# A coupling layer in three products per block, and feed-forward products over four PSUM banks

## The chip, the cores and the metric

The kernel runs on all 8 cores of one Trainium2 chip. Each core takes 2 of the 16 sequences and works without the others. The metric is the device time of the slowest core, in microseconds (us).

## What is computed

Each sequence has 2048 tokens of width 1024. The output is x + attention(LN(x)) + ffn(LN(x)). Attention has 16 heads; the part that matters here is the feed-forward, three cycles of a small network whose scalar output mixes the state with its "twist":

```python
def _coupling_net(h, ...):
    h = _gelu(h @ w1 + b1)        # 1024 -> 1024
    h = _gelu(h @ w2 + b2)        # 1024 -> 512
    h = _gelu(h @ w3 + b3)        # 512 -> 256
    return sigmoid(h @ w4 + b4)   # 256 -> 1
def _twist(x):
    o_r, o_i, p_r, p_i = jnp.split(x, 4, axis=-1)
    return jnp.concatenate([p_r, -p_i, -o_r, o_i], axis=-1)
out = x
for _ in range(3):
    tf = _coupling_net(out, ...)
    coupling = 0.1 + adaptive_range * (0.7 * gf + 0.3 * tf - 0.5) * 2.0
    out = out + coupling * _twist(out)
```

Twisting twice gives the negative, so the state stays a combination of x and twist(x), with factors per token. The first layer is therefore needed only for u = x @ w1 and v = twist(x) @ w1; each cycle mixes u and v anew ("mix") before its GELU.

## The kernel before

One ordered list of stages (`order_of_work`) is built on the host, and each engine walks it in order, with semaphores between engines. Per sequence the kernel first computes attention (one pair of heads after another), then the feed-forward in 4 chunks (q) of 512 tokens. For a chunk, u and v are computed in 8 blocks of 128 features each (stages `u` and `vv`), 8 matmuls of 128x128 on 512 columns per block. Then come three cycles (it) of second layer (`f2`, 32 matmuls), third layer (`f3`, 2 x 4) and fourth layer (`f4b`, `f4t`); between cycles DVE mixes u and v in four parts (`mix`) and ScalarE applies the GELU. What a cycle needs is made in series, so TensorE is given independent work in between: u and v of the chunks ahead, and output projections `wo` of the token blocks behind. `u`, `vv`, `f2` and `f3` take turns in two PSUM banks, w0 and w1.

Of the kernel before, what the change touches and what calls it, by code (L numbers as in the profile page):

```python
# [17 lines left out]
NP = NH // 2  # L18
# [17 lines left out]
class Order:  # L36
    def __init__(self):
        self.stages = []
        self.uses = {}
        self.counts = {}  # L40
        self.index = {}
        self.place = {}
        self.w = 0
# [9 lines left out]
    def wbank(self):  # L53
        self.w += 1
        return f"w{self.w % 2}"

# [7 lines left out]
def order_of_work():  # L64
# [32 lines left out]
    def attention(s, lead, pace):  # L97
        turns, owed = [], []
        clock = {"pe": 0.0, "act": 0.0, "w0": 0.0, "w1": 0.0}
        ends = {-2: 0.0, -1: 0.0}  # L100

        def turn():
            o.add("otr", *turns.pop(0), bank=o.wbank())
            bank = f"w{o.w % 2}"
            clock["pe"] = max(clock["pe"], clock[bank]) + 0.45
            clock[bank] = clock["pe"] + 1.0

        def give(st):
            if st[0] in ("qk", "v"):
                if st[-1] == 0:  # L110
                    put(st)
                    bank = f"w{o.w % 2}"
                    clock["pe"] = max(clock["pe"], clock[bank])
                    clock["unit"] = bank
                else:
                    put(st)
                clock["pe"] += 0.22
                return
            put(st)
            if st[0] in ("qexp", "ln1p"):  # L120
                clock["act"] = max(clock["act"], clock["pe"] + 0.2) + 0.54
                if st[0] == "qexp":
                    clock[clock["unit"]] = clock["act"]
            elif st[0] == "vev":
                clock[clock["unit"]] = clock["pe"] + 1.2

        o.add("sa", *step_key(s, 0))
        for j in range(NP):
# [34 lines left out]
            if j == NP - 1:  # L163
                side.setdefault(0, []).extend([("ld_w1", s), ("ld_wo", s), ("ld_gw1", s)])
                side.setdefault(40, []).append(("negw", s))
                for n in range(32):
                    side.setdefault(26 + 28 * n // 32, []).append(("gc1", s, n))
            total, given, pos, held = sum(st[0] in ("qk", "v") for st in fills), 0, 0, []
            marks = [(-1, 0)] + (pace if j == 0 else []) + [(59, total)]
            for i in range(64):  # L170
                n = j * 64 + i
                clock["pe"] = max(clock["pe"], ends[n - 2] + 0.15) + 0.22
                o.add("sb", *step_key(s, n))
                clock["act"] = max(clock["act"], clock["pe"] + 0.3) + 0.925
                ends[n] = clock["act"]
                if n + 1 < NP * 64:
                    clock["pe"] += 0.22
                    o.add("sa", *step_key(s, n + 1))
                if n >= 2:
                    owed.append(n - 2)  # L180
                    if (n - 2) % 8:
                        while owed:
                            pv(s, owed.pop(0), turns)
                            clock["pe"] += 0.24
# [15 lines left out]
                while pos < len(fills):  # L200
# [11 lines left out]
                    else:  # L212
                        give(st)
# [12 lines left out]
    for s in range(BATCH):  # L226
# [61 lines left out]
        def unit(kind, q, ob):  # L288
            o.add(kind, s, q, ob, bank=o.wbank())

# [17 lines left out]

        def fill(units):
            for kind, *key in units:  # L310
                if kind == "wo":
                    tb, h = key
                    while h == 0 and tb - 2 in due:
                        flush()
                    o.add("wo", s, tb, h, bank=f"s{tb % 2}" if h == 0 else None)
                    if h:
                        due.append(tb)
                else:
                    unit(kind, *key)
# [7 lines left out]
        def norm_out(tb):  # L327
            if s == 0:
                o.add("lntr", 1, tb, bank=f"s{tb % 2}")

        def wo(tb):
            return [("wo", tb, 0), ("wo", tb, 1)]

        def vu(kind, q, lo=0, hi=CK):
            return [(kind, q, ob) for ob in range(lo, hi)]

        for ob in range(CK):
            unit("u", 0, ob)
            if ob == 1:
                o.add("otr", s, NP - 1, 1, bank=o.wbank())  # L340
            if ob == 4:
                o.add("gca", s)

        for q in range(NCH):


            pool = [vu("vv", 0) + vu("u", 1) + vu("vv", 1, 0, 4), vu("vv", 1, 4) + vu("u", 2) + vu("vv", 2, 0, 2),
                    vu("vv", 2, 2) + vu("u", 3), vu("vv", 3)][q]

            def take(n):  # L350
                got, pool[:] = pool[:n], pool[n:]
                return got

            b = 4 * q - 4
            a0, b0, c0, m0 = take(2), take(2), take(1), take(4)
            if q == 0:
                e0, a1, b1, c1, m1, e1, a2, b2 = take(2), take(1), take(1), take(1), take(4), take(2), [], []
            elif q < 3:
                e0, a1, b1, c1, m1, e1, a2, b2 = wo(b), wo(b + 1)[:1], wo(b + 1)[1:], take(1), take(4), wo(b + 2), wo(b + 3)[:1], wo(b + 3)[1:]
            elif s:  # L360
                e0, a1, b1, c1, m1, e1, a2, b2 = wo(b), wo(b + 1)[:1], wo(b + 1)[1:], [], wo(b + 2) + wo(b + 3), wo(b + 4), wo(b + 5)[:1], wo(b + 5)[1:]
            else:
                e0, a1, b1, c1, m1, e1, a2, b2 = wo(b), wo(b + 1)[:1], wo(b + 1)[1:], [], wo(b + 2), [], wo(b + 3)[:1], wo(b + 3)[1:]
            phases = ((a0, b0, c0, m0, e0), (a1, b1, c1, m1, e1), (a2, b2, take(len(pool)), [], []))
            for it in range(3):
                fa, fb, fc, fm, fe = phases[it]
                for ob in range(4):
                    o.add("f2", s, q, it, ob, bank=o.wbank())
                if q == 0 and it == 0:
                    o.add("gc2", s, bank="pv1")  # L370
                    o.add("gcb", s)
                fill(fa)
                flush()
                o.add("f3", s, q, it, 0, bank=o.wbank())
                fill(fb)
# [3 lines left out]
                o.add("f3", s, q, it, 1, bank=o.wbank())  # L379
                if q == 0 and it == 0:  # L380
                    o.add("gc3", s, bank="pv1")
                    o.add("gcc", s)
                fill(fc)
                flush(q == 3)
                if it < 2:
                    o.add("f4b", s, q, it, bank="pv0")
                o.add("f4t", s, q, it, bank="pv1")
                if it < 2:

                    for g in range(4):  # L390
                        fill(fm[g + 1:g + 2] if it and g else fm[0:2] if it else fm[g:g + 1])
                        o.add("mix", s, q, it + 1, g)
                    fill(fe)
# [4 lines left out]
                else:  # L398
                    norm_out(4 * q + 3)
                    flush(q == 3)  # L400
        for tb in range(14 if s else 12, TB):
            fill(wo(tb))
# [6 lines left out]
def build_program():  # L409
# [89 lines left out]
    def halves(n):  # L499
# [9 lines left out]
             "tz_done cb_done tzt_done ct_done mix_step mix_done mixg_done al_step negw_done coef_step coef_done y_done twist_done").split()  # L509
# [4 lines left out]
    def pw(bank):  # L514
        return ps_w[int(bank[1])]

    def pe_program(pe):
        def free(bank, n):
            if n > 1:
                pe.wait_ge(sem[f"{bank}_free"], n - 1)  # L520

        pe.wait_ge(sem["ident_ld"], 16)
        for kind, key in o.stages:
# [102 lines left out]
            elif kind == "gc2":  # L626
# [3 lines left out]
                pe.wait_ge(sem["exp_done"], STEPS * (s + 1))  # L630
                free(bank, n)
                for ob in range(2):
                    for k in range(4):
                        mm = pe.matmul(ps_pv[1][:, ob:ob + 1], gw2t[:, k * 256 + ob * 128:k * 256 + (ob + 1) * 128], hg1[:, k:k + 1],
                                       start=(k == 0), stop=(k == 3))
                mm.then_inc(sem["pv1_full"], 1)
            elif kind == "gc3":
                (s,) = key
                bank, n = at(kind, *key)
                free(bank, n)  # L640
                for k in range(2):
                    mm = pe.matmul(ps_pv[1][:, 0:1], gw3r[:, k * 128:(k + 1) * 128], hg2[:, k:k + 1], start=(k == 0), stop=(k == 1))
                mm.then_inc(sem["pv1_full"], 1)
            elif kind in ("u", "vv"):
                s, q, ob = key
                bank, n = at(kind, *key)
                if q == 0 and ob == 0:
                    pe.wait_ge(sem["w1_ld"], 16 * (s + 1)) if kind == "u" else pe.wait_ge(sem["negw_done"], s + 1)
                free(bank, n)
                for k in range(CK):  # L650

                    t = k if kind == "u" else (k + 4) % CK
                    if kind == "vv" and 2 <= t < 6:
                        lhs = nw1[:, (t - 2) * DM + ob * 128:(t - 2) * DM + (ob + 1) * 128]
                    else:
                        lhs = w1t[:, t * DM + ob * 128:t * DM + (ob + 1) * 128]
                    mm = pe.matmul(pw(bank)[:], lhs, xn[:, k * S + q * QT:k * S + (q + 1) * QT], start=(k == 0), stop=(k == CK - 1))  # L657
                mm.then_inc(sem[f"{bank}_full"], 1)
            elif kind == "f2":
# [4 lines left out]
                free(bank, n)  # L664
                for k in range(CK):
                    if ob == 0 and it and k in (0, 4, 6):
                        pe.wait_ge(sem["mixg_done"], 2 * nth("mix", s, q, it, max(1, k // 2)))
                    if ob == 0 and it == 0 and k in (0, CK - 1):
                        for kk in ((CK - 3, CK - 2) if k == 0 else (k,)):
                            hb, hn = at("u", s, q, kk)  # L670
# [4 lines left out]
            elif kind == "f3":  # L675
# [6 lines left out]
                free(bank, n)  # L682
# [4 lines left out]
            elif kind in ("f4b", "f4t"):  # L687
# [5 lines left out]
                free(bank, n)  # L693
                if kind == "f4b":
                    for k in range(2):
                        mm = pe.matmul(ps_pv[0][:], w4r[:, k * 128:(k + 1) * 128], h3[:, k * QT:(k + 1) * QT], start=(k == 0), stop=(k == 1))
                else:
                    for b in range(4):
                        for k in range(2):
                            mm = pe.matmul(ps_pv[1][:, b:b + 1], h3[:, k * QT + b * 128:k * QT + (b + 1) * 128], w4r[:, k * 128:k * 128 + 1],  # L700
# [28 lines left out]
    def act_program(act):  # L729
# [6 lines left out]
        for kind, key in o.stages:  # L736
# [65 lines left out]
            elif kind == "gcb":  # L802
                (s,) = key
                act.wait_ge(sem["pv1_full"], at("gc2", s)[1])
                act.activation(hg2[:, 0:1], ps_pv[1][:, 0:1], AF.Gelu, bias=sm[:, C_GB2:C_GB2 + 1], scale=1.0)
                act.activation(hg2[:, 1:2], ps_pv[1][:, 1:2], AF.Gelu, bias=sm[:, C_GB2 + 1:C_GB2 + 2], scale=1.0).then_inc(sem["pv1_free"], 1)
            elif kind == "gcc":
                (s,) = key
                act.wait_ge(sem["pv1_full"], at("gc3", s)[1])
# [472 lines left out]
```

## Time and profile before

| | |
|---|---|
| time, median of 3 runs | 1887.66 us (1884.1 to 2053.81) |
| the profiled execution: its time, its span | 1885.23 us, 1883.7 us |
| TensorE busy | 1703.0 us (90%), 16692 matmuls |
| ScalarE busy | 1476.6 us (78%) |
| DVE busy | 790.3 us (42%) |
| granted TensorE clock, mean of each core | 0.981 to 0.984 |
| chain that ended last, by engine | PE 62%, ACT 18%, issue 9%, DVE 9%, DMA 2% |

The chain is followed back from the last instruction to what released each step. "Issue" is time in which an engine waited for nothing that the profile shows. In the page's slices of the whole span the feed-forward stages are the stretches where ScalarE falls to 4 to 7 tenths (about slices 14 to 20 and 34 to 39):

```profile
## 2 busy tenths in 40 slices
PE   4799999999999998999768999999999999899985
...
DVE  7434355454331044455553344344333212354453
ACT  5789999999999756555537999999999994455543
...
PEclk9899999999999999999989999999999999999997
```

### The profile page before, as it was taken

How to read it: one execution, taken by the hardware profiler on the slowest of the kernel's cores; microseconds unless marked ns; L12 is line 12 of the kernel's file. 1: busy time of each engine (PE TensorE's matmuls, PEld its weight loads, DVE VectorE, ACT ScalarE, POOL GpSimd, SP SyncE). 2: the span in 40 equal slices, each digit the busy share in tenths (PEclk: the TensorE clock that was granted, in tenths of full speed). 3: DMA queues.
4: the chain of work that ended last, by engine and by line, in shares of the span. 5: the costliest groups of instructions: out<-in, count | busy, mean ns of one | idle time of the engine just before them, and what ended most of it. 6: DMA issues, size and time to landing. Idle time of an engine off the chain costs nothing.

```text
span 1883.7 us, 46169 instructions; the slowest of 8 cores (1878.8 to 1883.7 us)
## 1 busy us (share of the span) xinstructions
PE 1703.0 (90%) x16692; PEld 989.7 (53%) x16692; DVE 790.3 (42%) x1410; ACT 1476.6 (78%) x2112; POOL 14.9 (1%) x34
## 2 busy tenths in 40 slices
PE   4799999999999998999768999999999999899985
PEld 3556666666666543444335666666666664343432
DVE  7434355454331044455553344344333212354453
ACT  5789999999999756555537999999999994455543
POOL 0000000000000000000000000000000000000000
PEclk9899999999999999999989999999999999999997
DMA  8211112111009001322521100100100440011212
GB/s 241 32 18 19 19 35 52 41 35 52 2 2 191 1 23 46 111 68 82 143 89 19 19 2 19 19 2 19 19 2 2 94 88 1 1 45 57 79 57 101
DMA packets 21238, 91.76 MB, mean 49 GB/s; under 512 B 2592, under 2 KB 2848, under 8 KB 20000
## 3 DMA queue, kind: packets, MB, share of 16 engines
q1 hardware_dynamic: 17280, 65.07, 10.6%
q0 software_dynamic: 3744, 23.73, 7.5%
q8 instruction: 148, 2.42, 0.5%
q14 instruction: 66, 0.54, 0.1%
HBM read 95.73 MB, written 16.78 MB: 60 GB/s over the span
## 4 chain that ended last, share of the span: by engine, by line
PE 62%; ACT 18%; issue 9%; DVE 9%; DMA 2%; ACTq 0%; DVEq 0%; SPq 0%
PE ring L577 18%; PE ps_pv L597 9%; PE ps_w L559 9%; PE ps_w L672 8%; ACT pt L791 8%; PE ps_w L657 6%; PE ps_w L545 4%; PE ring L714 3%; ACT mag L778 2%; PE ps_w L684 2%; ACT pt L793 1%; ACT pt L794 1%; DVE yt L1111 1%; ACT etmp L768 1%; DMA out<-yt 1%
## 5 line engine op out<-in xcount | busy, mean ns | idle before, releaser
L791 ACT ACTIVATE pt<-ring 128x1024 bf16<-128x1024 f32 x819 | 809.5, 1047 | 25.7 <-PE ring L577 20.2
L577 PE MATMUL ring<-qe,ke 128*128 128x512 bf16 x2048 | 612.5, 379 | 58.3 <-ACT pt L791 20.5
L597 PEld LDWEIGHTS ps_pv<-V,pt 128*128 128x128 bf16 x8192 | 364.7, 97 | 185.1 <-issue 21.4
L597 PE MATMUL ps_pv<-V,pt 128*128 128x65 bf16 x8192 | 394.3, 193 | 4.8 <-DVE V L944 2.0
L559 PE MATMUL ps_w<-xn,wqk 128*128 128x512 bf16 x1024 | 318.8, 385 | 7.9 <-DVE V L944 3.4
L577 PEld LDWEIGHTS ring<-qe,ke 128*128 128x128 bf16 x2048 | 191.6, 99 | 216.9 <-issue 122.9
L833 ACT ACTIVATE h<-ps_w,sm 128x512 bf16<-128x512 f32 x144 | 98.6, 687 | 171.5 <-PE ps_w L672 94.2
L964 DVE RECIPROCAL rec<-ps_pv 128x4 f32<-128x4 f32 x128 | 23.3, 182 | 472.8 <-PE ps_pv L597 472.8
L657 PE MATMUL ps_w<-xn,w1t 128*128 128x512 bf16 x768 | 181.6, 379 | 11.7 <-ACT ub L818 8.3
L545 PE MATMUL ps_w<-wqk,xn 128*128 128x128 bf16 x2048 | 163.2, 221 | 0.5
L793 ACT ACTIVATE pt<-ring 128x512 bf16<-128x512 f32 x205 | 125.9, 614 | 11.9 <-PE ring L577 10.3
L545 PEld LDWEIGHTS ps_w<-wqk,xn 128*128 128x128 bf16 x2048 | 125.9, 99 | 17.0 <-issue 1.6
L714 PE MATMUL ring<-woT,ai 128*128 128x512 bf16 x512 | 119.9, 386 | 16.4 <-DVE yt L1120 16.4
L794 ACT ACTIVATE pt<-ring 128x512 bf16<-128x512 f32 x205 | 127.3, 621 | 0.0
L657 PEld LDWEIGHTS ps_w<-xn,w1t 128*128 128x128 bf16 x768 | 73.4, 97 | 102.3 <-issue 18.0
L672 PE MATMUL ps_w<-h1B,w2t 128*128 128x512 bf16 x384 | 89.8, 387 | 14.9 <-ACT h1B L826 13.0
L559 PEld LDWEIGHTS ps_w<-xn,wqk 128*128 128x128 bf16 x1024 | 80.0, 99 | 37.3 <-issue 15.2
L672 PE MATMUL ps_w<-h1A,w2t 128*128 128x512 bf16 x384 | 87.4, 384 | 9.1 <-ACT h1A L826 7.2
L714 PEld LDWEIGHTS ring<-woT,ai 128*128 128x128 bf16 x512 | 50.3, 99 | 78.5 <-issue 21.2
L778 ACT ACTIVATE mag<-etmp 128x512 bf16<-128x512 f32 x128 | 83.0, 649 | 10.1 <-DVE qe L957 7.6
L768 ACT ACTIVATE etmp<-ps_w 128x512 f32<-128x512 f32 x128 | 77.0, 601 | 13.9 <-PE ps_w L559 13.6
L979 DVE COPY ai<-ps_w 128x1024 bf16<-128x1024 bf16 x32 | 22.1, 691 | 124.5 <-PE ps_w L611 124.5
(132 smaller groups left out, 1485.4 us busy)
## 6 DMA issues: line engine op xcount, KB each, us to landing
ut<-x SPq DMA_DIRECT2D x32, 512.0 KB, 3.8
xt<-x SPq DMA_DIRECT2D x32, 512.0 KB, 4.1
out<-yt SPq DMA_DIRECT2D x32, 512.0 KB, 3.3
wqk<-wqk POOLq DMA_DIRECT2D x16, 768.0 KB, 7.8
lx<-x SPq DMA_DIRECT2D x16, 512.0 KB, 7.3
w1t<-cnw POOLq DMA_DIRECT2D x2, 2048.0 KB, 22.5
woT<-wo POOLq DMA_DIRECT2D x2, 2048.0 KB, 43.7
gw<-gcw SPq DMA_DIRECT2D x2, 2048.0 KB, 23.2
```

The lines of the kernel that those rows point to most:

```text
L545: mm = pe.matmul(pw(bank)[:, b * 128:(b + 1) * 128], xn[:, c * S + tb * 128:c * S + (tb + 1) * 128], wqk[j % 2][:, (2 * CK + c) * 128:(2 * ...
L559: mm = pe.matmul(pw(bank)[:], wqk[j % 2][:, (w * CK + c) * 128:(w * CK + c + 1) * 128], xn[:, c * S + ch * 512:c * S + (ch + 1) * 512], st ...
L577: mm = pe.matmul(ring[:, bank * 512:(bank + 1) * 512], ke[j % 2][hh][:, blk * 128:(blk + 1) * 128], qe[j % 2][hh][:, qc * 512:(qc + 1) * 5 ...
L597: mm = pe.matmul(ps_pv[0][:, t * (D + 1):(t + 1) * (D + 1)], pt[n % 4][:, (4 * half + t) * 128:(4 * half + t + 1) * 128], V[j % 2][:, at_v ...
L657: mm = pe.matmul(pw(bank)[:], lhs, xn[:, k * S + q * QT:k * S + (q + 1) * QT], start=(k == 0), stop=(k == CK - 1))
L672: mm = pe.matmul(pw(bank)[:], w2t[:, k * 512 + ob * 128:k * 512 + (ob + 1) * 128], h1[q % 2][:, k * QT:(k + 1) * QT], start=(k == 0), stop ...
L714: mm = pe.matmul(ps_s[tb % 2][:, h * 512:(h + 1) * 512], ai[c][:, tb * 128:(tb + 1) * 128], woT[:, c * DM + h * 512:c * DM + (h + 1) * 512 ...
L778: act.activation(mag[half % 2][:, to:to + 512], etmp[:, e:e + 512], AF.Ln, bias=1.0, scale=1.0).then_inc(sem["ln1p_done"], 1)
L791: act.activation(pt[n % 4][:], ring[:, b0 * 512:b0 * 512 + 1024], AF.Exp, bias=-8.0, scale=0.125).then_inc(sem["exp_done"], 1)
L793: act.activation(pt[n % 4][:, 0:512], ring[:, b0 * 512:b0 * 512 + 512], AF.Exp, bias=-8.0, scale=0.125)
L794: act.activation(pt[n % 4][:, 512:1024], ring[:, 0:512], AF.Exp, bias=-8.0, scale=0.125).then_inc(sem["exp_done"], 1)
L833: act.activation(dst[:, ob * QT:(ob + 1) * QT], pw(bank)[:], AF.Gelu, bias=sm[:, off + ob:off + ob + 1], scale=1.0).then_inc(sem[f"{bank}_ ...
```

## The change

The first layer uses the shared products of Gauss. With the state in halves a (features 0 to 511) and p (512 to 1023), and w1 in the matching row blocks, four half products (u from a and p, v from a and p) become three: `vv`, with weights `nw1` made of differences of w1's blocks, on the untouched first half of x; `k1`, with w1's first four blocks on x's halves added or subtracted (`xs`, done by DVE in place); `ue`, with changed second blocks of w1 on x's second half. u = k1 + ue is summed in one PSUM bank; v = vv + k1 is added by DVE between `k1` and `ue`. Each of the three has 4 matmuls per block.

```diff
+        def uu(q):
+            got = [("k1", q, 0)]
+            for ob in range(1, CK):
+                got += [("k1", q, ob), ("ue", q, ob - 1)]
+            return got + [("ue", q, CK - 1)]
...
-            elif kind in ("u", "vv"):
...
-                for k in range(CK):
+            elif kind == "vv":
...
+                for k in range(4):
+                    mm = pe.matmul(pw(bank)[:], nw1[:, k * DM + ob * 128:k * DM + (ob + 1) * 128],
+                                   xn[:, k * S + q * QT:k * S + (q + 1) * QT], start=(k == 0), stop=(k == 3))
...
+            elif kind == "k1":
...
+                for k in range(4):
+                    if ob == 0 and k in (0, 2):
+                        pe.wait_ge(sem["xs_done"], 2 * nth("xs", s, q) - (k == 0))
+                    mm = pe.matmul(pw(bank)[:], w1t[:, k * DM + ob * 128:k * DM + (ob + 1) * 128],
+                                   xn[:, k * S + q * QT:k * S + (q + 1) * QT], start=(k == 0), stop=(k == 3))
+                mm.then_inc(sem["k1_done"], 1)
+            elif kind == "ue":
...
+                pe.wait_ge(sem["vadd_done"], nth("k1", *key))
+                for k in range(4, CK):
+                    mm = pe.matmul(pw(bank)[:], w1t[:, k * DM + ob * 128:k * DM + (ob + 1) * 128],
+                                   xn[:, k * S + q * QT:k * S + (q + 1) * QT], start=False, stop=(k == CK - 1), skip_group_check=True)
```

On DVE, four stages make the weights in the last pair of heads of the attention, `xs` changes x, and each block of v gets an addition more:

```diff
+            elif kind == "xs":
...
+                v.tensor_add(x3[:, 0:2, :], x3[:, 0:2, :], x3[:, 4:6, :]).then_inc(sem["xs_done"], 1)
+                v.tensor_sub(x3[:, 2:4, :], x3[:, 2:4, :], x3[:, 6:8, :]).then_inc(sem["xs_done"], 1)
+            elif kind == "k1":
...
+                v_ = vt_[q % 2][:, ob * QT:(ob + 1) * QT]
+                v.tensor_add(v_, pw(bank)[:], v_).then_inc(sem["vadd_done"], 1)
             elif kind == "negw":
...
+                    op = v.scalar_tensor_tensor(nw1[:, 0:2 * DM], w1t[:, 0:2 * DM], -1.0, w1t[:, 4 * DM:6 * DM], ALU.mult, ALU.subtract)
...
+                    op = v.tensor_sub(nw1[:, 2 * DM:4 * DM], w1t[:, 6 * DM:8 * DM], w1t[:, 2 * DM:4 * DM])
...
+                    op = v.tensor_sub(w1t[:, 4 * DM:6 * DM], w1t[:, 4 * DM:6 * DM], w1t[:, 0:2 * DM])
...
+                    op = v.tensor_add(w1t[:, 6 * DM:8 * DM], w1t[:, 6 * DM:8 * DM], w1t[:, 2 * DM:4 * DM])
```

All products of the feed-forward but `wo` turn through four banks, a bank that holds an unfinished u being passed over. The two that are new to them held attention's outputs (pv0) and the fifth part of the score ring (pv1):

```diff
+    def bank4(self, banks=("w0", "pv0", "w1", "pv1")):
+        while True:
+            self.r += 1
+            bank = ("w0", "pv0", "w1", "pv1")[self.r % 4]
+            if bank in banks and bank not in self.held:
+                return bank
```

The independent work is handed out anew. A unit of `vv`, `k1` or `ue` weighs 1 (4 matmuls), half an output projection weighs 2 (8 matmuls), and each gap of a chunk takes its share of the chunk's pool; output projections are spread over the chunks differently:

```diff
-            pool = [vu("vv", 0) + vu("u", 1) + vu("vv", 1, 0, 4), vu("vv", 1, 4) + vu("u", 2) + vu("vv", 2, 0, 2),
-                    vu("vv", 2, 2) + vu("u", 3), vu("vv", 3)][q]
...
+        fill([("xs", 0)] + vv(1, 0, 2) + uu(0))
+        SHARE = ((3, 2, 2, (2, 2, 2, 2), 4), (2, 2, 2, (3, 2, 2, 1), 4), (1, 1, 3, (), 0))
         for q in range(NCH):
+            pool = [vv(1, 2) + [("xs", 1)] + uu(1) + vv(2, 0, 4),
+                    merge(vv(2, 4) + [("xs", 2)] + uu(2) + vv(3, 0, 4), wo(0, 2)),
+                    merge(vv(3, 4) + [("xs", 3)] + uu(3), wo(2, 5)),
+                    wo(5, 14 if s else 12)][q]
...
             for it in range(3):
                 for ob in range(4):
-                    o.add("f2", s, q, it, ob, bank=o.wbank())
+                    o.add("f2", s, q, it, ob, bank=o.bank4())
...
-                fill(fa)
+                take(fa)
```

## Rows read from the trace of the kernel before

**Rows 1.** Chain of waits, 700 to 935 us: start us, us, engine and line.

```profile
721.01 6.92 PE ps_w L672 x32
...
737.10 1.73 PE ps_w L657 x8
...
794.61 6.91 PE ps_w L672 x32
...
867.12 6.91 PE ps_w L672 x32
...
926.89 3.61 PE ps_w L672 x16
```

**Rows 2.** Chain of waits, 1740 to 1884 us.

```profile
1756.15 0.43 PE ps_pv L696 x2
...
1768.97 0.71 ACT h1A L826
```

**Rows 3.** Instructions by line, 700 to 935 us: busy us, mean ns, idle before.

```profile
L1062 DVE CAST vb<-ps_w 128x512 bf16<-128x512 f32 x16 | 10.9, 688 | 18.6 <-PE ps_w L657 18.5
```

More of the change, by code:

```diff
@@ L42, in __init__ @@
         self.place = {}
-        self.w = 0
+        self.w = self.r = 0
+        self.held = []
     def add(self, kind, *key, bank=None):
@@ L98, in attention @@
         turns, owed = [], []
-        clock = {"pe": 0.0, "act": 0.0, "w0": 0.0, "w1": 0.0}
-        ends = {-2: 0.0, -1: 0.0}
         def turn():
             o.add("otr", *turns.pop(0), bank=o.wbank())
[L104 to L125, printed above, removed]
         o.add("sa", *step_key(s, 0))
@@ L164, in attention @@
                 side.setdefault(0, []).extend([("ld_w1", s), ("ld_wo", s), ("ld_gw1", s)])
-                side.setdefault(40, []).append(("negw", s))
+                for r, i in enumerate((35, 43, 51, 53)):
+                    side.setdefault(i, []).append(("negw", s, r))
                 for n in range(32):
@@ L212, in attention @@
                     else:
-                        give(st)
+                        put(st)
                 while held and i % 8 not in (7, 0):
@@ L307, in flush, with one @@
                         o.add("ldx", s, tb + 2, bank=f"x{tb % 2}")
-        def fill(units):
[L310 to L319, printed above, removed]
+        def one(kind, *key):
+            if kind == "wo":
+                tb, h = key
+                while h == 0 and tb - 2 in due:
+                    flush()
+                o.add("wo", s, tb, h, bank=f"s{tb % 2}" if h == 0 else None)
+                if h:
+                    due.append(tb)
+            elif kind == "xs":
+                o.add("xs", s, *key)
+            elif kind == "ue":
+                o.add("ue", s, *key)
+                o.held.remove(o.at("k1", s, *key)[0])
+            else:
+                bank = o.bank4()
+                o.add(kind, s, *key, bank=bank)
+                if kind == "k1":
+                    o.held.append(bank)
+        WEIGHT = {"vv": 1, "k1": 1, "ue": 1, "xs": 0, "wo": 2}
+        def fill(units):
+            for st in units:
+                one(*st)
         def norm(tb):
@@ L328, in norm_out, with wo @@
             if s == 0:
+                if pool and pool[0][0] == "wo" and pool[0][2] == 1:
+                    one(*pool.pop(0))
+                while any(t % 2 == tb % 2 for t in due):
+                    flush()
                 o.add("lntr", 1, tb, bank=f"s{tb % 2}")
[L331 to L335, printed above, removed]
+        def wo(lo, hi):
+            return [("wo", tb, h) for tb in range(lo, hi) for h in range(2)]
@@ new lines, in vv, with merge @@
+        def vv(q, lo=0, hi=CK):
+            return [("vv", q, ob) for ob in range(lo, hi)]
+        def uu(q):
[3 more added lines that the diff above has]
+            return got + [("ue", q, CK - 1)]
+        def merge(a, b):
+            wa, wb = sum(WEIGHT[st[0]] for st in a), sum(WEIGHT[st[0]] for st in b)
+            got, na, nb = [], 0, 0
+            a, b = list(a), list(b)
+            while a or b:
+                if b and (not a or (nb + 1) * wa <= na * wb):
+                    got.append(b.pop(0))
+                    nb += 2
+                else:
+                    got.append(a.pop(0))
+                    na += WEIGHT[got[-1][0]]
+            return got
@@ L337, in order_of_work @@
         for ob in range(CK):
-            unit("u", 0, ob)
+            one("vv", 0, ob)
             if ob == 1:
-                o.add("otr", s, NP - 1, 1, bank=o.wbank())
+                o.add("otr", s, NP - 1, 1, bank=o.bank4(("w0", "w1")))
             if ob == 4:
                 o.add("gca", s)
+        fill([("xs", 0)] + vv(1, 0, 2) + uu(0))
+        SHARE = ((3, 2, 2, (2, 2, 2, 2), 4), (2, 2, 2, (3, 2, 2, 1), 4), (1, 1, 3, (), 0))
         for q in range(NCH):
-            pool = [vu("vv", 0) + vu("u", 1) + vu("vv", 1, 0, 4), vu("vv", 1, 4) + vu("u", 2) + vu("vv", 2, 0, 2),
-                    vu("vv", 2, 2) + vu("u", 3), vu("vv", 3)][q]
@@ L350, in take @@
[L350 to L363, printed above, removed]
@@ L364, in order_of_work @@
-            phases = ((a0, b0, c0, m0, e0), (a1, b1, c1, m1, e1), (a2, b2, take(len(pool)), [], []))
+            pool = [vv(1, 2) + [("xs", 1)] + uu(1) + vv(2, 0, 4),
+                    merge(vv(2, 4) + [("xs", 2)] + uu(2) + vv(3, 0, 4), wo(0, 2)),
+                    merge(vv(3, 4) + [("xs", 3)] + uu(3), wo(2, 5)),
+                    wo(5, 14 if s else 12)][q]
+            total = sum(WEIGHT[st[0]] for st in pool)
+            parts = sum(sum(x if isinstance(x, tuple) else (x,)) for ph in SHARE for x in ph)
@@ L365, in order_of_work, with take @@
+            asked, taken = [0], [0]
+            def take(share):
+                asked[0] += share
+                got = []
+                while pool and taken[0] + WEIGHT[pool[0][0]] / 2 <= asked[0] * total / parts:
+                    got.append(pool.pop(0))
+                    taken[0] += WEIGHT[got[-1][0]]
+                    one(*got[-1])
             for it in range(3):
-                fa, fb, fc, fm, fe = phases[it]
+                fa, fb, fc, fm, fe = SHARE[it]
                 for ob in range(4):
-                    o.add("f2", s, q, it, ob, bank=o.wbank())
+                    o.add("f2", s, q, it, ob, bank=o.bank4())
@@ L369, in order_of_work @@
                 if q == 0 and it == 0:
-                    o.add("gc2", s, bank="pv1")
+                    o.add("gc2", s, bank=o.bank4())
                     o.add("gcb", s)
-                fill(fa)
+                take(fa)
                 flush()
-                o.add("f3", s, q, it, 0, bank=o.wbank())
-                fill(fb)
+                o.add("f3", s, q, it, 0, bank=o.bank4())
+                take(fb)
                 if it:
@@ L378, in order_of_work @@
                     norm(4 * q + 2 * it - 1)
-                o.add("f3", s, q, it, 1, bank=o.wbank())
+                o.add("f3", s, q, it, 1, bank=o.bank4())
                 if q == 0 and it == 0:
-                    o.add("gc3", s, bank="pv1")
+                    o.add("gc3", s, bank=o.bank4())
                     o.add("gcc", s)
-                fill(fc)
+                take(fc)
                 flush(q == 3)
                 if it < 2:
-                    o.add("f4b", s, q, it, bank="pv0")
-                o.add("f4t", s, q, it, bank="pv1")
+                    o.add("f4b", s, q, it, bank=o.bank4())
+                o.add("f4t", s, q, it, bank=o.bank4())
                 if it < 2:
                     for g in range(4):
-                        fill(fm[g + 1:g + 2] if it and g else fm[0:2] if it else fm[g:g + 1])
+                        take(fm[g])
                         o.add("mix", s, q, it + 1, g)
-                    fill(fe)
+                    take(fe)
                     if it:
@@ L398, in order_of_work @@
                 else:
+                    fill(pool)
+                    pool.clear()
                     norm_out(4 * q + 3)
@@ L401, in order_of_work @@
         for tb in range(14 if s else 12, TB):
-            fill(wo(tb))
+            fill(wo(tb, tb + 1))
             flush()
@@ L514, in pw @@
     def pw(bank):
-        return ps_w[int(bank[1])]
+        return {"w0": ps_w[0], "w1": ps_w[1], "pv0": ps_pv[0], "pv1": ps_pv[1]}[bank]
     def pe_program(pe):
@@ L520, in free, with free_ffn @@
                 pe.wait_ge(sem[f"{bank}_free"], n - 1)
+        ring_taken = set()
+        def free_ffn(s, bank, n):
+            if bank == "pv1" and s not in ring_taken:
+                ring_taken.add(s)
+                pe.wait_ge(sem["exp_done"], STEPS * (s + 1))
+            free(bank, n)
         pe.wait_ge(sem["ident_ld"], 16)
@@ L647, in pe_program @@
                 if q == 0 and ob == 0:
-                    pe.wait_ge(sem["w1_ld"], 16 * (s + 1)) if kind == "u" else pe.wait_ge(sem["negw_done"], s + 1)
-                free(bank, n)
-                for k in range(CK):
[L652 to L657, printed above, removed]
+                    pe.wait_ge(sem["negw_done"], 4 * s + 2)
+                free_ffn(s, bank, n)
+                for k in range(4):
+                    mm = pe.matmul(pw(bank)[:], nw1[:, k * DM + ob * 128:k * DM + (ob + 1) * 128],
+                                   xn[:, k * S + q * QT:k * S + (q + 1) * QT], start=(k == 0), stop=(k == 3))
+                mm.then_inc(sem[f"{bank}_full"], 1)
+            elif kind == "k1":
+                s, q, ob = key
+                bank, n = at(kind, *key)
+                if q == 0 and ob == 0:
+                    pe.wait_ge(sem["w1_ld"], 16 * (s + 1))
+                free_ffn(s, bank, n)
+                for k in range(4):
[4 more added lines that the diff above has]
+                mm.then_inc(sem["k1_done"], 1)
+            elif kind == "ue":
+                s, q, ob = key
+                bank, n = at("k1", *key)
+                if q == 0 and ob == 0:
+                    pe.wait_ge(sem["negw_done"], 4 * (s + 1))
+                pe.wait_ge(sem["vadd_done"], nth("k1", *key))
+                for k in range(4, CK):
+                    mm = pe.matmul(pw(bank)[:], w1t[:, k * DM + ob * 128:k * DM + (ob + 1) * 128],
+                                   xn[:, k * S + q * QT:k * S + (q + 1) * QT], start=False, stop=(k == CK - 1), skip_group_check=True)
                 mm.then_inc(sem[f"{bank}_full"], 1)
@@ L663, in pe_program @@
                     pe.wait_ge(sem["w2_ld"], 16 * (s + 1))
-                free(bank, n)
+                free_ffn(s, bank, n)
                 for k in range(CK):
@@ L681, in pe_program @@
                         pe.wait_ge(sem[f"{hb}_free"], hn)
-                free(bank, n)
+                free_ffn(s, bank, n)
                 for k in range(4):
@@ L803, in act_program @@
                 (s,) = key
-                act.wait_ge(sem["pv1_full"], at("gc2", s)[1])
-                act.activation(hg2[:, 0:1], ps_pv[1][:, 0:1], AF.Gelu, bias=sm[:, C_GB2:C_GB2 + 1], scale=1.0)
-                act.activation(hg2[:, 1:2], ps_pv[1][:, 1:2], AF.Gelu, bias=sm[:, C_GB2 + 1:C_GB2 + 2], scale=1.0).then_inc(sem["pv1_free"], 1)
+                bank, n = at("gc2", s)
+                act.wait_ge(sem[f"{bank}_full"], n)
+                act.activation(hg2[:, 0:1], pw(bank)[:, 0:1], AF.Gelu, bias=sm[:, C_GB2:C_GB2 + 1], scale=1.0)
+                act.activation(hg2[:, 1:2], pw(bank)[:, 1:2], AF.Gelu, bias=sm[:, C_GB2 + 1:C_GB2 + 2], scale=1.0).then_inc(sem[f"{bank}_free"], 1)
             elif kind == "gcc":
                 (s,) = key
-                act.wait_ge(sem["pv1_full"], at("gc3", s)[1])
+                bank, n = at("gc3", s)
+                act.wait_ge(sem[f"{bank}_full"], n)
                 if s:
                     act.wait_ge(sem["cA_done"], s)
-                act.activation(tgf[:], ps_pv[1][:, 0:1], AF.Tanh, bias=gtmp[:, 0:1], scale=0.5).then_inc(sem["pv1_free"], 1)
-            elif kind == "u":
+                act.activation(tgf[:], pw(bank)[:, 0:1], AF.Tanh, bias=gtmp[:, 0:1], scale=0.5).then_inc(sem[f"{bank}_free"], 1)
+            elif kind == "ue":
                 s, q, ob = key
-                bank, n = at(kind, *key)
+                bank, n = at("k1", *key)
                 act.wait_ge(sem[f"{bank}_full"], n)
@@ L993, in dve_program @@
                 v.wait_ge(sem["cB_done"], 1)
-                v.wait_ge(sem["pv1_free"], at("gc3", s)[1])
+                bank, n = at("gc3", s)
+                v.wait_ge(sem[f"{bank}_free"], n)
                 v.tensor_scalar(cA[:], tgf[:], 0.7, None, ALU.mult).then_inc(sem["gtmp_done"], 1)
@@ L1004, in dve_program @@
                 v.wait_ge(sem["cA_done"], s + 1)
-                v.wait_ge(sem["pv0_free"], n)
+                v.wait_ge(sem[f"{bank}_free"], n)
                 k = nth(kind, *key)
@@ L1062, in dve_program @@
                 v.tensor_copy(vt_[q % 2][:, ob * QT:(ob + 1) * QT], pw(bank)[:]).then_inc(sem[f"{bank}_free"], 1)
-            elif kind == "negw":
-                (s,) = key
-                v.wait_ge(sem["w1_ld"], 16 * (s + 1))
-                if s:
-                    b, k = at("vv", s - 1, NCH - 1, CK - 1)
-                    v.wait_ge(sem[f"{b}_full"], k)
-                else:
-                    v.wait_ge(sem["lnorm_done"], TB)
-                v.tensor_scalar(nw1[:], w1t[:, 2 * DM:6 * DM], -1.0, None, ALU.mult).then_inc(sem["negw_done"], 1)
+            elif kind == "xs":
+                s, q = key
+                x3 = xn[:].rearrange("p (c t) -> p c t", c=CK)[:, :, q * QT:(q + 1) * QT]
+                b, k = at("vv", s, q, CK - 1)
+                v.wait_ge(sem[f"{b}_full"], k)
+                v.tensor_add(x3[:, 0:2, :], x3[:, 0:2, :], x3[:, 4:6, :]).then_inc(sem["xs_done"], 1)
+                v.tensor_sub(x3[:, 2:4, :], x3[:, 2:4, :], x3[:, 6:8, :]).then_inc(sem["xs_done"], 1)
+            elif kind == "k1":
+                s, q, ob = key
+                bank, n = at(kind, *key)
+                b, k = at("vv", s, q, ob)
+                v.wait_ge(sem[f"{b}_free"], k)
+                v.wait_ge(sem["k1_done"], nth(kind, *key))
+                v_ = vt_[q % 2][:, ob * QT:(ob + 1) * QT]
+                v.tensor_add(v_, pw(bank)[:], v_).then_inc(sem["vadd_done"], 1)
+            elif kind == "negw":
+                s, r = key
+                if r == 0:
+                    v.wait_ge(sem["w1_ld"], 16 * (s + 1))
+                    if s:
+                        b, k = at("k1", s - 1, NCH - 1, CK - 1)
+                        v.wait_ge(sem[f"{b}_full"], k)
+                    else:
+                        v.wait_ge(sem["lnorm_done"], TB)
+                    op = v.scalar_tensor_tensor(nw1[:, 0:2 * DM], w1t[:, 0:2 * DM], -1.0, w1t[:, 4 * DM:6 * DM], ALU.mult, ALU.subtract)
+                elif r == 1:
+                    op = v.tensor_sub(nw1[:, 2 * DM:4 * DM], w1t[:, 6 * DM:8 * DM], w1t[:, 2 * DM:4 * DM])
+                elif r == 2:
+                    v.wait_ge(sem["negw_done"], 4 * s + 1)
+                    op = v.tensor_sub(w1t[:, 4 * DM:6 * DM], w1t[:, 4 * DM:6 * DM], w1t[:, 0:2 * DM])
+                else:
+                    v.wait_ge(sem["negw_done"], 4 * s + 2)
+                    op = v.tensor_add(w1t[:, 6 * DM:8 * DM], w1t[:, 6 * DM:8 * DM], w1t[:, 2 * DM:4 * DM])
+                op.then_inc(sem["negw_done"], 1)
@@ L1083, in dve_program @@
                 if it == 1:
-                    for ob in (2 * g, 2 * g + 1):
-                        b, k = at("vv", s, q, ob)
-                        v.wait_ge(sem[f"{b}_free"], k)
+                    v.wait_ge(sem["vadd_done"], nth("k1", s, q, 2 * g + 1))
                     c_ = cb[0][:].unsqueeze(1).broadcast_to([128, 2, QT])
@@ L1132, in pool_program @@
                 elif s:
-                    b, n = at("vv", s - 1, NCH - 1, CK - 1)
+                    b, n = at("k1", s - 1, NCH - 1, CK - 1)
                     pool.wait_ge(sem[f"{b}_full"], n)
```

42 lines of the change are left out of this document (17 added, 25 removed).

## The prediction

> Between the attention stages the feed-forward stage is bound by TensorE, but only while it has independent products to put between the dependent ones. Eight matmuls of 512 columns take 1.73 us and a second layer (32) 6.92 us [rows 1], so 0.216 us each. The first coupling layer had 2 x 8 x 8 matmuls per chunk of 512 tokens; it gets 96 for 128, so over 8 chunks 256 matmuls go: 55.3 us of TensorE.
>
> Not all of it can come off. A chunk now runs 72.5 to 73.6 us from second layer to second layer (721.01, 794.61, 867.12) [rows 1]; its matmuls alone (312 x 0.216 = 67.4 us) with about 4 us of transposes and fourth-layer work fill that. In a chunk there are two stretches where TensorE depends on others: from the fourth layer's product at 1756.15 to the last mixed GELU's end at 1769.68 it is 13.5 us [rows 2], and the same between the first and second cycle, some 2 us less. The fillers for them shrink: 26 units of four matmuls (22.5 us) in the first chunk, 32 (27.6 us) in the two after it, in place of 34.6 and more. The last chunk before had 27.6 us of fillers and took from 867.12 to about 936, after the half layer at 926.89 [rows 1]: 69 us for 58 us of work. So I expect 60 to 66 us per middle chunk, with 4 to 8 us of TensorE idle, and little gained in the last chunks, which take over output projections and their waits.
>
> DVE gets 64 additions from PSUM at about 0.69 us, as the cast now costs [rows 3], and each stands in a chain of product, addition, second product. Four banks in place of two should keep these short units from waiting; I give that nothing of its own. Sum: 55.3 off, some 14 us back as idle time in the mixing stretches (about 2 us in each of 8 chunks, less one), gives 41: 1847 us.
>
> It would not be faster than 2% if the additions and the fewer fillers lengthen each mixing stretch by 2 us more than this; 16 stretches give 32 us back and 1879 us. A schedule that hides all would reach 1832.
>
> I predict 1847 us, 1826 to 1868; chances: faster by over 2% 0.55, within 2% 0.41, slower 0.04.

## The result, and the profile after

The changed kernel is 0.4% slower: ratio of its times to those of the kernel before 1.0038, 95% interval 1.0021 to 1.0054. The medians of 20 runs each are 1895.55 and 1885.39 us; the profiled execution took 1889.49 us, its span is 1888.0 us. Against about 1885 us of the kernel before, the ratio means some 7 us more.

The ratio leaves out the slow executions, three of the changed kernel and one of the kernel before. Of the other 17 of the changed kernel, eight have one or two pairs of cores with a lower mean clock (0.956 to 0.965; all other pairs 0.970 to 0.979) and took 1894 to 1902 us. The nine without such a pair took 1884 to 1891 us, the 19 of the kernel before 1884 to 1890. So most of the 7 us comes from these eight; what lowers the clock of a pair, and whether the change makes it more frequent, was not tested. The time is that of the slowest core, so one such pair sets it. Differences are therefore also given by the middle core: the median span over all cores of all executions that a ratio takes. It is 1882.2 us for the changed kernel and 1881.4 us for the kernel before, 0.8 us more.

The page of after (busy time of each engine, and three rows of the 40 slices):

```profile
PE 1674.6 (89%) x16436; PEld 966.8 (51%) x16436; DVE 849.3 (45%) x1496; ACT 1477.3 (78%) x2112; POOL 14.9 (1%) x34
...
PE   4799999999999978888768999999999998889875
...
DVE  7434355454431355454563344344333225354464
ACT  5789999999999555545547999999999984555553
...
PEclk9999999999999999998989999999999999999997
```

256 matmuls are gone (16692 to 16436) and DVE has 59 us more. TensorE's attention slices are the same. What was lost lies in the feed-forward slices, where TensorE's nines became eights. The mean granted clock, 0.981 to 0.984 on the cores before, is 0.970 to 0.976 after.

The next table is worked out from the starts of TensorE's matmuls: from the stage's first matmul over the first second-layer matmul of each chunk to the last output projection; medians of the 8 cores, us, for the two sequences. "Work" is each matmul's spacing at full clock (0.216 us for 512 columns), "half clock" what matmuls took more because the clock was low, "idle" the rest.

| part | before | after |
|---|---|---|
| lead (ahead of chunk 0's cycles) | 16.0 / 16.1 | 24.2 / 25.8 |
| chunk 0 | 73.5 / 74.3 | 68.1 / 68.2 |
| chunk 1 | 73.6 / 72.9 | 72.0 / 68.7 |
| chunk 2 | 72.5 / 70.5 | 72.2 / 70.1 |
| chunk 3 and the last projections | 87.0 / 91.2 | 84.2 / 95.7 |
| whole stage | 322.7 / 325.0 | 320.8 / 328.5 |
| of it work | 282.7 / 275.6 | 255.1 / 247.9 |
| half clock | 3.6 / 6.0 | 8.0 / 15.3 |
| idle | 37.4 / 43.4 | 58.5 / 65.3 |

TensorE's work fell by 55.3 us, as counted; idle time rose by 43 us and the low clock took 14 us more. Both stages together are 1.6 us longer, which fits the 0.8 us of the middle core. Chunks 1 and 2 lost 10 us of work each and are only 0.3 to 4.2 us shorter.

How a chunk spends this is seen in its second mixing stretch. TensorE in chunk 1 of the kernel before, core 1 (timeline: start, us, line, operation, and in brackets the idle time before it and what ended it), where [rows 2] answers to the same stretch of a later chunk:

```profile
765.25 0.59 PE L696 MATMUL ps_pv<-h,w4r 128*128 128x512 bf16 x2
...
772.79 3.62 PE L714 MATMUL ring<-woT,ai 128*128 128x512 bf16 x16
776.25 0.61 PE L531 MATMUL ring<-ident,xnb 128*128 128x128 bf16 x8
776.69 1.03 PE L672 MATMUL ps_w<-h1B,w2t 128*128 128x512 bf16 x4
778.28 0.59 PE L672 MATMUL ps_w<-h1B,w2t 128*128 128x512 bf16 x2 [0.56 <-ACT h1B L826]
780.28 2.32 PE L672 MATMUL ps_w<-h1B,w2t 128*128 128x512 bf16 x10 [1.41 <-ACT h1B L826]
783.45 3.61 PE L672 MATMUL ps_w<-h1B,w2t 128*128 128x512 bf16 x16 [0.85 <-ACT h L833]
```

And after, core 1, the same stretch:

```profile
762.62 0.59 PE L735 MATMUL ps_w<-h,w4r 128*128 128x512 bf16 x2 [0.17 <-issue]
...
769.37 1.02 PE L695 MATMUL ring<-xn,w1t 128*128 128x512 bf16 x4 [0.84 <-DVE va L1119]
771.96 1.02 PE L695 MATMUL ps_w<-xn,w1t 128*128 128x512 bf16 x4 [1.57 <-DVE va L1119]
772.83 1.03 PE L673 MATMUL ps_pv<-xn,nw 128*128 128x512 bf16 x4
773.69 1.89 PE L753 MATMUL ring<-woT,ai 128*128 128x512 bf16 x8
777.70 0.61 PE L554 MATMUL ring<-ident,xnb 128*128 128x128 bf16 x8 [2.12 <-DVE yt L1185]
778.14 1.89 PE L711 MATMUL ps_w<-h1B,w2t 128*128 128x512 bf16 x8
...
781.59 1.89 PE L711 MATMUL ps_w<-h1B,w2t 128*128 128x512 bf16 x8
```

Before, the fourth layer's product starts at 765.25 and the second layer's last 16 matmuls at 783.45, 18.2 us later; after, from 762.62 to 781.59 (the third block of 8) it is 19.0 us. TensorE has less to do in between and waits three times. DVE's order in that stretch of after says why (timeline, core 1):

```profile
766.53 0.69 DVE L1165 TENSOR_TENSOR ub<-ub,alb 128x1024 bf16<-128x1024 bf16 x1
...
767.93 0.69 DVE L1168 TENSOR_TENSOR ub<-ub,vb 128x1024 bf16<-128x1024 bf16 x1
768.54 0.68 DVE L1119 TENSOR_TENSOR va<-ring,va 128x512 bf16<-128x512 f32 x1
769.14 0.68 DVE L1165 TENSOR_TENSOR ub<-ub,alb 128x1024 bf16<-128x1024 bf16 x1
769.74 0.68 DVE L1166 TENSOR_TENSOR vb<-vb,cb 128x1024 bf16<-128x1024 bf16 x1
770.52 0.69 DVE L1168 TENSOR_TENSOR ub<-ub,vb 128x1024 bf16<-128x1024 bf16 x1
771.13 0.68 DVE L1119 TENSOR_TENSOR va<-ps_w,va 128x512 bf16<-128x512 f32 x1
...
775.12 0.69 DVE L1168 TENSOR_TENSOR ub<-ub,vb 128x1024 bf16<-128x1024 bf16 x1
775.73 0.68 DVE L1104 CAST vb<-ps_pv 128x512 bf16<-128x512 f32 x1
776.34 1.22 DVE L1185 TENSOR_TENSOR yt<-ring,yt 128x1024 f32<-128x1024 f32 x1
```

DVE has hardly a pause from 764.5 to 777.5 us, the cb and alb operations ahead of these rows included. The additions (L1119) stand between the mixing operations: `ue` waits until the addition's turn comes, and the mixing behind it waits for the addition. At the end the transposes of the next sequence's norm (L554) wait for a ring bank that the output addition L1185 gives free, which is queued behind all four mixes; on core 1, three such waits take 8.9 us in the first sequence's stage.

The kernel before was not free of this. In its stretch two casts of v (L1062) stood between the mixing operations (timeline, core 1):

```profile
769.43 0.69 DVE L1100 TENSOR_TENSOR ub<-ub,alb 128x1024 bf16<-128x1024 bf16 x1
...
771.43 0.68 DVE L1062 CAST va<-ps_w 128x512 bf16<-128x512 f32 x1
...
774.03 0.68 DVE L1062 CAST va<-ps_w 128x512 bf16<-128x512 f32 x1
...
778.01 0.69 DVE L1103 TENSOR_TENSOR ub<-ub,vb 128x1024 bf16<-128x1024 bf16 x1
```

So the mixing lasts 9.3 us in both, and what this stretch is longer by comes from the wait for the ring bank: the second layer began 3.4 us ahead of the end of the last mixed GELU before (776.69 and 780.13), and after it begins 0.6 us behind (778.14 and 777.53). Over all 16 mixing stretches, from `cb` to the last mixing operation (worked out from DVE's rows, median of the cores), DVE has 24 casts in between before, and 12 casts and 35 additions after; the stretches sum up to 151.4 us before and 167.8 us after.

### The profile page after: what moved, and what is told of

The parts are those of the page before. It is cut to its first block, busy times and chain, and to the rows that moved or that the text cites. A ratio compares the mean times of both kernels' runs of the same rounds, so it can differ in the third digit from the quotient of the medians.

```text
span 1888.0 us, 45933 instructions; the slowest of 8 cores (1877.9 to 1888.0 us)
## 1 busy us (share of the span) xinstructions
PE 1674.6 (89%) x16436; PEld 966.8 (51%) x16436; DVE 849.3 (45%) x1496; ACT 1477.3 (78%) x2112; POOL 14.9 (1%) x34
## 4 chain that ended last, share of the span: by engine, by line
PE 61%; ACT 18%; issue 9%; DVE 9%; DMA 2%; ACTq 1%; DVEq 0%; SPq 0%
PE ring L600 18%; PE ps_pv L620 9%; PE ps_w L582 9%; ACT pt L830 8%; PE ps_w L568 4%; PE ps_w L711 4%; PE ring L753 3%; ACT mag L817 2%; PE ps_pv L711 2%; PE ring L711 2%; ACT pt L832 1%; ACT pt L833 1%; PE ps_w L673 1%; PE ps_w L723 1%; PE ps_w L685 1%
## 5 line engine op out<-in xcount | busy, mean ns | idle before, releaser
L830 ACT ACTIVATE pt<-ring 128x1024 bf16<-128x1024 f32 x819 | 809.5, 1047 | 25.0 <-PE ring L600 19.4
L1005 DVE RECIPROCAL rec<-ps_pv 128x4 f32<-128x4 f32 x128 | 23.3, 182 | 474.0 <-PE ps_pv L620 474.0
L753 PE MATMUL ring<-woT,ai 128*128 128x512 bf16 x512 | 129.8, 407 | 21.9 <-DVE yt L1185 21.9
L874 ACT ACTIVATE h<-ps_w,sm 128x512 bf16<-128x512 f32 x74 | 50.7, 688 | 68.3 <-PE ps_w L711 39.7
L997 DVE TENSOR_TENSOR qe<-mag,Tc 64x1024 bf16<-64x1024 bf16 x64 | 43.8, 685 | 51.2 <-ACT mag L817 50.7
L1015 DVE TENSOR_TENSOR att<-ps_pv,rec 128x256 bf16<-128x256 f32 x128 | 54.4, 425 | 14.2 <-DVE rec L1005 1.2
L1176 DVE SCALAR_TENSOR_TENSOR yt<-xt,cf_br,yt 128x256 f32<-128x256 f32 x64 | 30.8, 482 | 65.2 <-ACT yt L900 65.2
L554 PE MATMUL ring<-ident,xnb 128*128 128x128 bf16 x256 | 23.8, 248 | 39.6 <-DVE xnb L977 31.4
```

Of the source, the lines that this page charges most:

```text
L753: mm = pe.matmul(ps_s[tb % 2][:, h * 512:(h + 1) * 512], ai[c][:, tb * 128:(tb + 1) * 128], woT[:, c * DM + h * 512:c * DM + (h + 1) * 512 ...
L830: act.activation(pt[n % 4][:], ring[:, b0 * 512:b0 * 512 + 1024], AF.Exp, bias=-8.0, scale=0.125).then_inc(sem["exp_done"], 1)
L1015: v.tensor_mul(dst, src, r_).then_inc(sem["pv0_free"], 1)
```

## The experiments

All ratios are to runs of the kernel before on the same chip, the changed kernel's own being 1.0038; the middle core of the kernel before was 1881.4 or 1881.5 us in these runs. Theory A: a chunk lasts as long as its chain of cycles through ScalarE and DVE, so TensorE's saving is mostly idle time. Theory B: TensorE's own work still sets the chunk, and new waits of single units ate the gain. Theory C: the saving would have been worth most of its 55 us, and the rest of the change lost it.

### Half of the fillers' matmuls left out of the changed kernel

```diff
-                for k in range(4):
+                ks = (0, 2) if q > 1 or (q == 1 and ob >= 2) else (0, 1, 2, 3)
+                for k in ks:
```

(in `vv`; in `k1` and `ue` likewise, with `q > 0`)

> The changed kernel with half of the matmuls of vv, k1 and ue left out (2 of 4), but only in the units that run between the cycles of a chunk as fillers: 22 vv, 24 k1, 24 ue per sequence. Order, waits, evictions and additions stay. It leaves out that part of the products. TensorE loses 70 x 2 x 0.216 = 30 us per sequence, 60 us in all. Theory A (a chunk now lasts as long as its chain of cycles through ScalarE and DVE, about 68 to 72 us, whatever TensorE has to do): the time stays within 8 us of the changed kernel, 1880 to 1893 us. Theory B (TensorE's own work still sets the chunk, and the 55 us went to new waits for single units): most of it comes off, 1835 to 1850 us.

Ratio 0.9993 (0.9973 to 1.0012): with 60 us of TensorE less it is 0.45%, 8.5 us, faster than the changed kernel; by the middle core (1872.2 us) 10 us. Work in the two stages fell from 503 to 442.6 us, idle time rose from 123.8 to 156.7 us, and the half clock's share from 23.3 to 40.2 us. Chunks 1 and 2 take 69.6 and 71.7 us in the first sequence, against 72.0 and 72.2, and 66.3 and 68.0 in the second, against 68.7 and 70.1. Theory B falls.

### The same halving in the lead only

```diff
+                ks = (0, 2) if q == 0 or (q == 1 and ob < 2) else (0, 1, 2, 3)
```

> The changed kernel with the same halving, but only in the 26 units that stand ahead of the first chunk's first cycle (vv, k1 and ue of chunk 0, two vv of chunk 1). It leaves out that part of the products. TensorE loses 26 x 2 x 0.216 = 11.2 us per sequence, 22.5 us in all, much less than in the fillers. Theory A: this stretch has no chain of cycles to hide under and comes off nearly in full, 15 to 22 us faster than the changed kernel, 1866 to 1874 us. Theory B: by its share of the matmuls, also 15 to 22 us; the two differ in what the fillers give beside it.

Ratio 0.9967 (0.9944 to 0.9989), 0.71% or 13 us faster than the changed kernel, and 13 us by the middle core too (1869.5 us): of 22.5 us of matmuls 13 came off, of 60 us in the fillers 8.5 to 10. The lead went from 24.2 and 25.8 us to 18.2 and 18.1. It missed the range by 2 us: at half the matmuls the lead has 6 us of idle time, in part waits for DVE. So more than half of the work ahead of the cycles is exposed, of the work between them about a sixth.

### One DVE operation left out of the mixing, after and before

```diff
-                    v.tensor_mul(u2, u2, a_)
```

> The changed kernel without the first multiplication of the second mixing (u by alpha is left out, so u is mixed wrongly from there): DVE, 45% busy, loses 4 x 0.61 = 2.4 us per chunk, 19.5 us over the 8 chunks, TensorE loses nothing. Theory A (the chain of cycles sets the chunk, and this operation stands in it): 13 to 20 us faster than the changed kernel, 1868 to 1875 us. Theory B (TensorE's work and the waits of single units set it): under 5 us, 1883 us or more.

> The kernel before with the same multiplication left out of the second mixing (19.5 us of DVE over the 8 chunks). In its middle chunks TensorE has 65 to 67 us of work in 70.5 to 73.6 us. Theory A (the chain was already nearly as long as TensorE's work, so that taking work from TensorE could not bring much): 5 to 14 us faster than before, 1871 to 1880 us, less than the same edit brings on the changed kernel. Theory B (before was bound by TensorE alone): under 3 us.

On the changed kernel 0.9893 (0.9876 to 0.9910), 1.45% or 27 us faster than it; on the kernel before 0.9897 (0.9877 to 0.9916), 19.4 us. By the middle core it is 20.5 us (1861.7) and 19.0 us (1862.4). TensorE's work is the same in both. In the kernel before I expected 5 to 14 us and nearly all of the 19.5 us came off: an operation of an engine that is busy 42% of the time was on the path that sets the pace already there. On the changed kernel too the middle core gained about the operation's own time. Its low-clock share fell too, from 23.3 to 16.0 us. The chain of waits of the kernel before had the operation in plain sight (chain, core 1, the stretch of [rows 2]; L1100 is the one left out):

```profile
1760.16 0.69 DVE ua L1100
1760.85 0.61 DVE va L1101
...
1762.16 0.69 DVE ua L1100
```

### The saving alone, in the kernel before

```diff
-                for k in range(CK):
+                for k in range(6):
...
-start=(k == 0), stop=(k == CK - 1))
+start=(k == 0), stop=(k == 5))
```

> The kernel before, order and banks as they were, with 6 of 8 matmuls in every unit of u and vv; the last two are left out. TensorE has to do exactly what the change leaves it: 256 matmuls of 512 columns less, 55 us. Nothing is added and nothing moved. Theory A (a chunk of the kernel before was already as long as its chain through ScalarE and DVE, so the saving as such is worth little): 5 to 18 us faster than before, 1869 to 1882 us; 7 us of it in the eight units ahead of the first chunk's cycles, where nothing hides. Theory C (the saving is worth most of its 55 us, and the change's additions, new order and longer lead lost it): 35 us faster or more, 1852 us or less.

Ratio 0.9908 (0.9893 to 0.9924): 17.4 us faster (14 to 20), at the upper end of theory A's range and half of what theory C asks; by the middle core 17.8 us (1863.7). The eight units ahead of the first chunk, from which I expected 7 us in all, gave 3.4 us (14.0 and 14.7 us for 16.0 and 16.1). TensorE, core 1, in the same stretch as above:

```profile
764.46 3.62 PE L714 MATMUL ring<-woT,ai 128*128 128x512 bf16 x16
767.91 0.61 PE L531 MATMUL ring<-ident,xnb 128*128 128x128 bf16 x8
768.81 1.02 PE L672 MATMUL ps_w<-h1B,w2t 128*128 128x512 bf16 x4 [0.29 <-ACT h1B L826]
771.41 0.59 PE L672 MATMUL ps_w<-h1B,w2t 128*128 128x512 bf16 x2 [1.58 <-ACT h1B L826]
773.41 2.32 PE L672 MATMUL ps_w<-h1B,w2t 128*128 128x512 bf16 x10 [1.41 <-ACT h1B L826]
776.58 3.61 PE L672 MATMUL ps_w<-h1B,w2t 128*128 128x512 bf16 x16 [0.85 <-ACT h L833]
```

The wait of 0.56 us for the mixed GELU has become two, of 0.29 and 1.58 us; those of 1.41 and 0.85 us are the same as before, to the hundredth. They belong to the chain and not to TensorE. Idle time in the two stages is 107.5 us, from 80.8 in the kernel before.

### The changed kernel without the additions

```diff
-                v_ = vt_[q % 2][:, ob * QT:(ob + 1) * QT]
-                v.tensor_add(v_, pw(bank)[:], v_).then_inc(sem["vadd_done"], 1)
...
-                pe.wait_ge(sem["vadd_done"], nth("k1", *key))
```

(the mixing waits for the casts of v instead)

> The changed kernel without DVE's 64 additions of k1 to v (left out; v is mixed as it came from vv), so that ue also no longer waits for them. DVE loses 64 x 0.61 = 39 us, of it about two additions in each of the 16 mixing stretches, 20 us. Theory A1 (additions in DVE's queue among the mixing operations lengthen the chain that sets the chunk, as much as they last): 12 to 25 us faster than the changed kernel, 1865 to 1880 us. Theory A2 (they are out of the chain, in time that DVE has over): under 5 us.

Ratio 0.9929 (0.9911 to 0.9946): 1.09%, 20.5 us, faster than the changed kernel; by the middle core (1868.1 us) 14.1 us. Both lie in the range of theory A1. The 14.1 us is the better measure of the additions, as single cores with a lower clock do not move the middle core much. Chunks 0 to 2 take 65.5, 70.4 and 70.5 us in the first sequence in place of 68.1, 72.0 and 72.2, and 64.9, 65.4 and 67.3 us in the second in place of 68.2, 68.7 and 70.1. The 16 mixing stretches sum up to 145.5 us on DVE, from 167.8 us.

Not tried: the four banks alone, the old hand-out of fillers with the three products, and the clock by itself.

## Why the prediction was wrong

Forecast were 1847 us, 1826 to 1868; measured were 0.4% more than before. Most of this 0.4%, some 7 us, goes with a lower clock on one or two pairs of cores in eight of 17 executions. By the middle core (the median span over all cores and executions) the changed kernel is 0.8 us slower. Either way the 55 us of matmuls bought nothing.

The main cause: in the feed-forward stage a chunk of tokens goes through three cycles of products, GELUs and mixing, and this chain through ScalarE and DVE already took nearly all of the 70 to 74 us of a chunk in the kernel before. Leaving out one DVE multiplication, 19.5 us in all, made the kernel before 19.4 us faster, with TensorE's work unchanged. Taking 256 matmuls (55 us) out of it, with nothing else changed, made it only 17.4 us faster. The change then put 64 additions into DVE's queue, and these took back most of that: without them the changed kernel is 14 us faster by the middle core, 20.5 us by the ratio.

Point by point:

- **256 matmuls less, 55.3 us of TensorE.** Right: the work in the two stages fell by 55.3 us.
- **Only 14 us of it come back as idle time, about 2 us in each of 8 chunks less one.** This is the step that failed: the feed-forward stage was taken as bound by TensorE, with the chain hidden under its work. Idle time rose by 43 us (80.8 to 123.8), and matmuls at half clock took 14 us more. The saving alone, without the additions and the new order, already comes back to two thirds: 17.4 us gained of 55.
- **A middle chunk takes 60 to 66 us.** Measured 68.7 to 72.2 us. The estimate took a chunk as TensorE's work and added gaps to it. The chain could have been timed by itself: the last chunk of the first sequence, with 58 us of work, had lasted 69 us, and this was read as a shortage of fillers alone; but the middle chunks last 65 to 73 us in every run with less TensorE work, be that work 45 us or 61.
- **An addition takes 0.69 us and stands in a chain of product, addition, second product.** The mechanism was right, but the sum gave it no term. It is worth 14 to 20.5 us. DVE, 45% busy over the span of the changed kernel, has hardly a pause for 13 us in a mixing stretch (764.5 to 777.5 us on core 1), and an addition queued there delays both the mixing behind it and the second product in front of which TensorE stands. From the coefficient to the last mixing operation DVE takes 167.8 us over the 16 stretches, 151.4 us before, and 145.5 us with the additions left out.
- **Nothing was said of the stretch ahead of the first chunk.** v now has to be there before u can be finished, so 26 units of four matmuls stand where 8 of eight stood: 24.2 and 25.8 us for 16.0 and 16.1, 18 us in all. Chunk 0, part of whose fillers moved there, gave 11.5 us of it back (73.5 and 74.3 to 68.1 and 68.2). Less hides there: halving the matmuls of this stretch gave 13 us for 22.5 us of work, halving those between the cycles 8.5 to 10 us for 60 us.
- **Little is gained in the last chunks.** Right, and in the second sequence it is a loss: 91.2 to 95.7 us. More output projections run there, and they wait for a ring bank that DVE frees. It is no effect of the additions: without them this part is no shorter (95.7 us). These are the waits of TensorE in the second sequence's stage, core 1, of before and after (waited for: us in total, times, longest):

```profile
PE ring L714 <- DVE yt L1120: 15.4, 2, 8.7
```

```profile
PE ring L753 <- DVE yt L1185: 21.0, 3, 8.3
```

- **The other side: if the additions and the fewer fillers lengthened each of 16 stretches by 2 us more, it would be 1879 us.** Right in kind, and still too fast.

The clock is a second, smaller way in which idle time costs. TensorE of the changed kernel, core 1, chunk 0, second mixing stretch, and the granted clock there (columns: stretch, busy us and instructions by engine, clock, DMA):

```profile
697.10 1.02 PE L695 MATMUL ps_w<-xn,w1t 128*128 128x512 bf16 x4 [0.42 <-DVE vb L1119]
...
699.70 1.02 PE L695 MATMUL ring<-xn,w1t 128*128 128x512 bf16 x4 [0.71 <-DVE vb L1119]
702.30 1.81 PE L695 MATMUL ps_w<-xn,w1t 128*128 128x512 bf16 x4 [1.58 <-DVE vb L1119]
```

```profile
698.00:702.20 4.20, 2.01 (x9) 0.58 (x7) 3.99 (x8) 2.94 (x5) 0.00 (x0) 1.00 0.02 6
702.20:705.60 3.40, 3.30 (x8) 1.19 (x9) 3.19 (x6) 2.12 (x4) 0.00 (x0) 0.53 0.00 0
705.60:709.00 3.40, 2.83 (x19) 1.30 (x18) 1.87 (x3) 2.76 (x5) 0.00 (x0) 0.97 0.15 42
```

In the 4.2 us from 698.0 TensorE had run 9 matmuls, with two waits for the additions and a third just before, and the clock then fell from 2.4 to 1.2 GHz for the next units: four matmuls take 1.81 us instead of 1.02. After the longer waits for the ring bank in the last chunk, sixteen matmuls take 6.4 us instead of the 3.6 that sixteen take at full clock:

```profile
1802.61 6.41 PE L753 MATMUL ring<-woT,ai 128*128 128x512 bf16 x16 [4.59 <-DVE yt L1185]
...
1836.70 6.43 PE L753 MATMUL ring<-woT,ai 128*128 128x512 bf16 x16 [8.05 <-DVE yt L1185]
```

The Trainium skill ("TensorE: Matmul & The Clock Gate", HAM oscillation — how this bites in real kernels) tells of waits between bursts after which the next burst starts throttled. This trace agrees behind the waits of 4.59 and 8.05 us, and shows it behind the shorter waits above too.

What the low clock costs in the end was not isolated; the 14 us are what TensorE's matmuls took more, and not all of it need reach the end.

The accounts close thus, by the middle core: the saving alone -17.8 us, the additions +14.1 us, the whole change +0.8 us, so 4.5 us are left for the longer lead, the other order (shorter chunks 0, the transposes' waits, the last chunk) and the banks together. By the ratios it is -17.4, +20.5 and +7 us, which leaves 4 us; here the slowest cores of single executions count fully. What is left is no more than the intervals of these ratios, and how it divides stays open. Whether the saving and the additions would cost the same apart from each other as they do together was not tested either.

## What to carry to other kernels

Before taking work from the engine that is 90% busy, time the dependent chain of one iteration by itself: find an iteration that has less filler work and see whether it is any shorter, or take one operation of a "half idle" engine out and see whether its full time comes off. If it does, the filler work that hides the chain is free, and removing it buys idle time. An algebraic trick that trades products for additions moves work from the hidden side to the chain if the additions go through the queue of an engine that the chain uses.

## What the runs showed of the hardware

The kernels with less work for TensorE were granted a lower clock. With 256 matmuls left out of the kernel before, the cores' mean was 0.973 to 0.978, against 0.981 to 0.984 with them; the changed kernel has 0.970 to 0.976, and with half of its fillers' matmuls left out four cores have 0.959 to 0.963 and four 0.947 to 0.951. With one DVE multiplication left out, so that TensorE waits less, it was 0.977 to 0.984 on the changed kernel.

The clock fell after short waits too: 0.42, 0.71 and 1.58 us, between 696.7 and 702.3 us on core 1 of the changed kernel, were followed by a stretch at 0.53. It did not always: in the next chunk waits of 0.84 and 1.57 us passed, and the four matmuls behind each took 1.02 us, as at full clock.

The four cores with 0.947 to 0.951, two of each die, were granted 0.81 in stretches that add up to about 150 us between 924 and 1087 us, most of it in attention, while another core was granted 0.99 to 1.00 in the same time (core 4 against core 0). They took 1876 to 1883 us, the other four 1866 to 1874 us.
